# Start-up of a two-convolution kernel: band rows laid out in five parts, fills after conv 1's taps and of edges alone, conv 2's taps one step earlier

**Trace summary.** The page is one execution under the profiler, slowest core; times in us unless marked ns, Lnnn a source line. Parts: engine busy times, 40 slices in busy tenths (PEclk is TensorE's granted clock), DMA queues, the critical chain, the costliest instruction groups (busy, mean ns, idle before and its releaser), DMA issues.

```text
span 3184.0 us, 76492 instructions
## 1 busy us (share of the span) xinstructions
PE 2851.3 (90%) x28676; PEld 1805.6 (57%) x28676; DVE 2818.7 (89%) x5372; ACT 2161.2 (68%) x3969; POOL 2188.2 (69%) x2321
## 2 busy tenths in 40 slices
PE   0388999999999999999999999999999999999996
PEld 0155655565555655666665666655666665556663
DVE  3377999989999999999999999998999999999985
ACT  1175777777777776777777777776777776777771
POOL 3165767776777776777767677766777777777773
PEclk9898999999999999999999999999999999999997
DMA  3599888888888888888988888898888898888876
GB/s 89 139 237 232 234 233 232 233 228 224 229 234 232 240 236 216 238 231 232 243 223 237 227 239 236 231 241 223 226 230 244 231 237 227 232 237 227 241 174 174
DMA packets 966521, 712.45 MB, mean 224 GB/s; under 512 B 102918, under 2 KB 904710, under 8 KB 966086
## 3 DMA queue, kind: packets, MB, share of 16 engines
q1 hardware_dynamic: 511494, 383.52, 46.2%
q10 hardware_dynamic: 405504, 201.38, 22.3%
q0 software_dynamic: 49152, 122.65, 15.9%
HBM read 259.73 MB, written 220.81 MB: 151 GB/s over the span
## 4 chain that ended last, share of the span: by engine, by line
DVE 30%; POOL 22%; DMA 16%; issue 13%; PE 7%; ACT 6%; ACTq 3%; SPq 3%; DVEq 0%; POOLq 0%
POOL H L638 17%; DMA BT<-H 15%; DVE H L466 6%; DVE X L483 6%; DVE BT L506 5%; DVE BN L475 5%; PE PS L735 4%; PE PS L768 3%; POOL H L660 3%; ACTq L568 3%; ACT Z L557 2%; ACT H L554 2%; POOL BT L652 2%; SPq L268 2%; DVE TMP L429 1%
## 5 line engine op out<-in xcount | busy, mean ns | idle before, releaser
L735 PE MATMUL PS<-H,BAND 128*128 128x512 f16 x6912 | 1576.4, 388 | 79.4 <-DMA BAND<-rows 69.3
L735 PEld LDWEIGHTS PS<-H,BAND 128*128 128x128 f16 x6912 | 1019.6, 150 | 611.7 <-issue 100.1
L660 POOL TENSOR_TENSOR H<-Z,H 128x512 f16<-128x512 f32 x768 | 839.7, 1094 | 731.5 <-ACT Z L557 730.8
L768 PE MATMUL PS<-BT,BAND 118*32 118x512 f16 x21504 | 1258.2, 389 | 65.5 <-issue 37.2
L768 PEld LDWEIGHTS PS<-BT,BAND 118*32 118x32 f16 x21504 | 756.1, 132 | 521.8 <-issue 165.5
L554 ACT ACTIVATE H<-X,RB 128x512 f16<-128x512 f32 x768 | 619.4, 806 | 467.8 <-DVE H L466 439.2
L638 POOL TENSOR_SCALAR H<-X,RB 128x512 f16<-128x512 f32 x768 | 877.8, 1152 | 82.1 <-DVE RB L437 68.0
L506 DVE COPY BT<-BT 39x4256 f16<-39x4256 f16 x384 | 567.5, 1478 | 146.6 <-DMA BT<-H 136.8
L557 ACT ACTIVATE Z<-X,RB 128x512 f32<-128x512 f32 x768 | 615.5, 801 | 0.0
L537 ACT ACTIVATE Z<-X,RB 128x512 f32<-128x512 f32 x768 | 561.3, 802 | 30.4 <-issue 23.9
L580 ACT ACTIVATE DUMP<-X 128x512 bf16<-128x512 f32 x768 | 472.7, 617 | 149.2 <-DVE X L483 143.7
(11 more groups left out here) (48 smaller groups left out, 510.1 us busy)
## 6 DMA issues: line engine op xcount, KB each, us to landing
X<-in_x SPq DMA_DIRECT2D x768, 256.0 KB, 5.6
out_y<-X ACTq DMA_DIRECT2D x768, 256.0 KB, 6.6
BT<-H POOLq DMA_DIRECT2D x384, 162.1 KB, 5.2
BT<-H POOLq DMA_DIRECT2D x384, 149.6 KB, 5.2
BT<-H SPq DMA_DIRECT2D x576, 99.8 KB
BT<-H SPq DMA_DIRECT2D x384, 62.3 KB
BT<-H SPq DMA_DIRECT2D x192, 83.1 KB
rows<-v_all SPq DMA_DIRECT2D x8, 1638.0 KB, 11.2
```

What stands on the lines that cost most here:

```text
L660: g.tensor_tensor(part(H1, n, 1, img, O1, P1), Z[:, img, :].rearrange("p (c w) -> p c w", c=CC), part(H1, n, 0, img, O1, P1), ALU.subtract ...
L735: last = mm(PA[:, ch, :], band[:, j, ws, :], data[:, :, O1 - 1 + j:O1 - 1 + j + W], start=k == 0, stop=k == 3 * K1 - 1)
L768: last = mm(banks2(n)[b * BL:(b + 1) * BL, ch, :], band[:, j, :], rows, start=j == 0, stop=j == K2 - 1, tile_position=(0, b * BL))
```

**Starting point.**

| what | value |
|---|---|
| time, median of 3 runs | 3190.64 us (3185.75 to 3199.57) |
| the profiled execution: its time, its span | 3185.82 us, 3184.0 us |
| TensorE matmul (PE) busy | 2851.3 us (90%) |
| VectorE (DVE) busy | 2818.7 us (89%) |
| GpSimd (POOL) busy | 2188.2 us (69%) |
| ScalarE (ACT) busy | 2161.2 us (68%) |
| PE busy in tenths, 40 equal slices of the span | 0388999999999999999999999999999999999996 |
| DMA busy in tenths, the same slices | 3599888888888888888988888898888898888876 |
| TensorE clock granted, mean | 0.974 of full speed |

**Task.**

```python
def reference(x, L0_conv_k, L1_conv_weight):
    # L0_conv_k (384, 1, 3, 3), padding 1; L1_conv_weight (384, 1, 7, 7), padding 3
    x = x + _L0_conv_ref(_gn(x), L0_conv_k)        # depthwise 3x3
    x = x + _L1_conv_ref(_gn(x), L1_conv_weight)   # depthwise 7x7
    return x

def _L1_conv_ref(x, weight):
    w_sym = (weight + rot90(weight, 1) + rot90(weight, 2) + rot90(weight, 3)) * 0.25
    return _dwconv(x, w_sym, stride=1, pad=3)

def _gn(v, G=32, eps=1e-5):
    g = v.reshape(B_, G, C_ // G, H_, W_)
    m = jnp.mean(g, axis=(2, 3, 4), keepdims=True)
    s = jnp.var(g, axis=(2, 3, 4), keepdims=True)
    return ((g - m) / jnp.sqrt(s + eps)).reshape(v.shape)
```

**Patch.**

`rows1` is laid out by five DMAs instead of two: the first group's alone as before, and the other 31 groups' in four parts of 7, 8, 8 and 8 groups, issued in steps 0 to 3 behind the load of `x` of that step, where one DMA for all 31 stood ahead of the steps. The destination of these DMAs is spelled out with three dimensions. The loads of `x` move ahead of the conv 2 work in SyncE's step. The store of conv 2's vectors moves from step 0 to step 1, its first layout to step 2 with the others in steps 3 to 9 (before: steps 0 to 7), and the first two band loads of conv 2 three steps later. VectorE adds conv 2's rotated taps at step -2 and prepares them at step -1 (before: -1 and 0). GpSimd's large fills wait until conv 1's taps are prepared; of `H1` and `H2` only the edges are filled, no longer the whole tiles, and `BT` is filled at step 2 in place of step 1.

```diff
--- before.py
+++ after.py
@@ -42,6 +42,7 @@
 HIGH_LANDED = 16 * NB
 LOW_LANDED = 16 * NB * 2
 CUT = 4
+CUTS1 = 4
 ZS, WS = 64.0, 256.0
 EPS = 1e-5
 
@@ -215,7 +216,9 @@
 
             def cut1(g0, g1):
 
-                sp.dma_start(rows1[g0 * CPU_:g1 * CPU_],
+                first = rows1[g0 * CPU_:g0 * CPU_ + 1]
+                sp.dma_start(bass.AP(rows1.tensor, first.offset,
+                                     [[Q * CC * R1, (g1 - g0) * CPU_], [CC * R1, Q], [1, CC * R1]]),
                              bass.AP(v1_all.tensor, g0 * GC * V1 + (Q - 1) * CC * 2 * K1,
                                      [[CC * V1, (g1 - g0) * CPU_], [-CC * 2 * K1, Q], [1, CC * R1]])
                              ).then_inc(rows1_cut[g0 > 0], 16)
@@ -256,7 +259,7 @@
                     g = at(n - c) // GCH
                     if n >= GCH:
                         if n == GCH:
-                            sp.wait_ge(rows1_cut[1], 16)
+                            sp.wait_ge(rows1_cut[1], 16 * CUTS1)
                         wait_apart(sp, conv1_done, at(n) - CPU_ + 1)
                     elif n == 0:
                         sp.wait_ge(rows1_cut[0], 16)
@@ -269,18 +272,34 @@
                                      rows1[g * CPU_ + c, :, k0:k0 + (m1 - m0) * CC * 2 * K1]
                                      ).then_inc(band1_loaded[c], 16)
 
-                n = t
+                n = t + AHEAD
+                if real(n) and n >= AHEAD - 2:
+                    if n // CPU_ == RING - 1:
+
+                        sp.wait_ge(vectors_stored[0], 16)
+                        sp.wait_ge(vectors_stored[1], 16)
+                        sp.wait_ge(scales_summed, 2)
+                    if n >= BODY:
+                        wait_apart(sp, stored[n % BODY], (at(n - n % BODY) // BODY) * (16 * NI))
+                    load(n, at)
+
+                if 0 <= t < CUTS1:
+                    cut1(1 + t * (G - 1) // CUTS1, 1 + (t + 1) * (G - 1) // CUTS1)
+                if t == 1:
+                    sp.wait_ge(prep[1], PREP[1])
+                    sp.wait_ge(zeroed, 14)
+                    sp.dma_start(v2_all, v2_sb).then_inc(vectors_stored[1], 16)
+                if t == 2:
+                    sp.wait_ge(vectors_stored[1], 16)
+                    cut2(0, CUT)
+                if t == 3:
+                    sp.wait_ge(rows2_cut[0], 16)
+
+                n = t - 3 if t < GCH else t
                 if real(n) and n % GCH == 0:
                     g = at(n) // GCH
                     half = (n // GCH) % 2
-                    if n == 0:
-                        sp.wait_ge(prep[1], PREP[1])
-                        sp.wait_ge(zeroed, 12)
-                        sp.dma_start(v2_all, v2_sb).then_inc(vectors_stored[1], 16)
-                        sp.wait_ge(vectors_stored[1], 16)
-                        cut2(0, CUT)
-                        sp.wait_ge(rows2_cut[0], 16)
-                    elif n >= 2 * GCH:
+                    if n >= 2 * GCH:
                         if n == 2 * GCH:
                             sp.wait_ge(rows2_cut[1], (G // CUT - 1) * 16)
                         wait_apart(sp, conv2_done, at(n) - GCH)
@@ -289,19 +308,8 @@
                         sp.dma_start(BAND2[to:to + r1 - r0, half, :, :].rearrange("r c k -> r (c k)"),
                                      rows2[r0:r1, g, which * GC * B2:(which + 1) * GC * B2]
                                      ).then_inc(band2_loaded[half], 16)
-                if 0 < t < G // CUT:
-                    cut2(t * CUT, (t + 1) * CUT)
-
-                n = t + AHEAD
-                if real(n) and n >= AHEAD - 2:
-                    if n // CPU_ == RING - 1:
-
-                        sp.wait_ge(vectors_stored[0], 16)
-                        sp.wait_ge(vectors_stored[1], 16)
-                        sp.wait_ge(scales_summed, 2)
-                    if n >= BODY:
-                        wait_apart(sp, stored[n % BODY], (at(n - n % BODY) // BODY) * (16 * NI))
-                    load(n, at)
+                if 3 <= t < G // CUT + 2:
+                    cut2((t - 2) * CUT, (t - 1) * CUT)
 
                 n = t - 4
                 if real(n):
@@ -319,7 +327,6 @@
             sp.dma_start(v1_all, v1_sb).then_inc(vectors_stored[0], 16)
             sp.wait_ge(vectors_stored[0], 16)
             cut1(0, 1)
-            cut1(1, G)
             walk(sp, slot)
             for place in range(BODY):
                 sp.wait_ge(stored[place], NCH // BODY * 16 * NI)
@@ -513,10 +520,10 @@
                 if t > NCH + 1:
                     add_conv2(t - 6, at)
 
-                if t == -1:
+                if t == -2:
                     dve.wait_ge(taps_loaded[1], 16)
                     add_rotations()
-                if t == 0:
+                if t == -1:
                     prepare(1)
 
             walk(dve, slot)
@@ -544,7 +551,7 @@
                 rb = RB[:, 0, (n // CPU_) % 2]
                 if img == 0:
                     if n == 0:
-                        act.wait_ge(zeroed, 9)
+                        act.wait_ge(zeroed, 10)
                     if n >= 2:
                         wait_apart(act, conv1_done, at(n) - 1)
                 if real(n - 5):
@@ -620,11 +627,19 @@
             g.memset(ONES1[:], 1.0 / P).then_inc(zeroed, 1)
             g.memset(ONES2[:], 1.0 / (GC * P * W)).then_inc(zeroed, 1)
 
-            for whole in (BAND1[:], H1[:]):
-                g.memset(flat32(whole), 0.0).then_inc(zeroed, 1)
-            for whole in (H2[:], v2_sb, BAND2[:]):
-                g.memset(flat32(whole), 0.0).then_inc(zeroed, 1)
-            pool.wait_ge(zeroed, 12)
+
+            pool.wait_ge(prep[0], PREP[0])
+            g.memset(flat32(BAND1[:]), 0.0).then_inc(zeroed, 1)
+            edges1 = H1[:].rearrange("p a b c (i q) -> p (a b c i) q", q=P1)
+            g.memset(edges1[:, :, 0:O1], 0.0).then_inc(zeroed, 1)
+            g.memset(edges1[:, :, O1 + W:P1], 0.0).then_inc(zeroed, 1)
+            g.memset(flat32(v2_sb), 0.0).then_inc(zeroed, 1)
+            edges2 = H2[:].rearrange("p a b c l -> p (a b c) l")
+            g.memset(edges2[:, :, 0:NI * P2].rearrange("p x (i q) -> p x i q", q=P2)[:, :, :, 0:O2],
+                     0.0).then_inc(zeroed, 1)
+            g.memset(edges2[:, :, NI * P2:L2], 0.0).then_inc(zeroed, 1)
+            g.memset(flat32(BAND2[:]), 0.0).then_inc(zeroed, 1)
+            pool.wait_ge(zeroed, 14)
 
             def high_parts2(n, at):
 
@@ -666,7 +681,7 @@
                     gather_high(t - 4)
                 if real(t + 1):
                     low_parts1(t + 1, at)
-                if t == 1:
+                if t == 2:
 
                     pool.wait_ge(vectors_stored[1], 16)
                     g.memset(flat32(BT[:]), 0.0).then_inc(blocks_zeroed, 1)
```

More of the change, by code:

```diff
@@ L270, in slot @@
                                      ).then_inc(band1_loaded[c], 16)
-                n = t
-                if real(n) and n % GCH == 0:
-                    g = at(n) // GCH
-                    half = (n // GCH) % 2
-                    if n == 0:
-                        sp.wait_ge(prep[1], PREP[1])
-                        sp.wait_ge(zeroed, 12)
-                        sp.dma_start(v2_all, v2_sb).then_inc(vectors_stored[1], 16)
-                        sp.wait_ge(vectors_stored[1], 16)
-                        cut2(0, CUT)
-                        sp.wait_ge(rows2_cut[0], 16)
-                    elif n >= 2 * GCH:
[L284 to L291, removed]
-                if 0 < t < G // CUT:
-                    cut2(t * CUT, (t + 1) * CUT)
                 n = t + AHEAD
@@ L304, in slot @@
                     load(n, at)
+                if 0 <= t < CUTS1:
[10 more added lines that the diff above has]
+                n = t - 3 if t < GCH else t
+                if real(n) and n % GCH == 0:
+                    g = at(n) // GCH
+                    half = (n // GCH) % 2
+                    if n >= 2 * GCH:
+                        if n == 2 * GCH:
+                            sp.wait_ge(rows2_cut[1], (G // CUT - 1) * 16)
+                        wait_apart(sp, conv2_done, at(n) - GCH)
+                    for to, r0, r1, which in ((0, 0, WIN, 0), (AGAIN, 0, WIN, 1), (LOW1, 0, SPLIT, 0),
+                                              (LOW2, SPLIT, WIN, 0)):
+                        sp.dma_start(BAND2[to:to + r1 - r0, half, :, :].rearrange("r c k -> r (c k)"),
+                                     rows2[r0:r1, g, which * GC * B2:(which + 1) * GC * B2]
+                                     ).then_inc(band2_loaded[half], 16)
+                if 3 <= t < G // CUT + 2:
+                    cut2((t - 2) * CUT, (t - 1) * CUT)
                 n = t - 4
```

**Estimate beforehand.** Only the start could move, where one DMA queue sets the time; TensorE is 90% busy or more from about 300 us. 69 + 10 + 20 - 12 - 7 = 80 us off 3190.6 gave about 3110 us, range 3085 to 3135.

**Outcome.** New time over old: 0.9751, so faster.

The changed kernel takes 3117.18 us (median of 4 runs, 3105.53 to 3119.35) beside 3195.11 us for the kernel before: ratio 0.9751, 95% interval 0.9714 to 0.9788, or 77.9 us less. The profiled execution after took 3105.53 us with a span of 3103.7 us; it is the fastest of its four.

What follows compares the result with a forecast made beforehand.

Steps and rivals of the forecast that it cites:

- The first term: Start, conv 1's first matmul: moving the 31 groups' layout from in front of the first band load removes nearly all of 69 us.
- case of ending slower: Parts still on three engines hold x loads (64 us lost), steps 4 to 9 lose 20, other credits fail: about 3208 us; slower 0.02.
- the charge of 12 us: Start: the layout's bytes now travel while other transfers want the engines, about 0.20 of 62 us, 12 us given back.
- The second term: Start, VectorE's tap instruction: fills no longer hold it for 18.5 us, but loads of x then bound; 10 us credited.
- The third term: Conv 1 of chunk 2, waiting until 157 us: x loads first and conv 2's taps earlier gain 20 us.
- the 7 us for conv 2's late layouts: Conv 2's layouts come two steps later, beside its gathers, where the DMA share is already 0.99; 7 us given back.

**Why the prediction was right, and where its terms were off.**

The main cause of the 78 us is that the table of band rows for 31 groups is no longer written by one DMA of 93 rows. That DMA ran at a share of 0.20 of the 16 DMA engines, about three of them, at 69 GB/s, for about 70 us (an estimate: its 4743 KB at that rate), and it held back the transfers behind it on its queue. With the four smaller parts alone, left where the one DMA had stood, the engines' share was 0.80 at 277 GB/s, and the kernel took 3143.4 us beside 3193.6, 50.1 us less.

**The sum.** Forecast were 80 us off the start, 3110 us; measured were 77.9 us, 3117.2 us. In the traces the layout cost 59.8 us, the fills 14.1 and conv 2's order 21.5, together the 95 us by which conv 1 of the third chunk (step 2) starts earlier, where 69, 10 and 20 were credited; some 18 us of them are gone again in the medians, where 19 were charged. The direction, the stage and the size were right, but the terms were not: errors of both signs met, and that the sum came so close is in part luck.

**The first term, 69 us for the stall ahead of conv 1, named the wrong part of the edit as its cause.** The prediction took the layout's new place, behind the first band load, as what removes the stall. With the new place but still one DMA, the kernel took 3155.8 us, 38.6 more than the changed kernel: conv 1 started on time at 28.5 us, but step 3 at 117.7 in place of 74.7 us, because the loads of x behind the layout stood 72 us in the queue. With the parts but not the place, 50 us were gained; the new place then adds what is left of that stall, 9.7 us at the start of conv 1 (52.3 against 42.6 us, the start with the fills of before). The prediction had read the share of 0.20 as three engines and used it only for the charge and for its case of ending slower, in which the parts too run on three engines; it should have asked what the new row counts do to that share. (The 3208 us of that case do not come out of its terms, which give 3206 without the charge of 12 us and 3218 with it.)

**That the row count is what matters was tested, not only argued.** With the 3 and the 93 rows written as one DMA of 96 rows, in the old place, the layout took 19.6 us at a share of 0.89, and the kernel 3143.9 us beside 3192.6. The Trainium skill, "DMA: Bandwidth & Descriptors", section "Why a DMA increments its semaphore by 16 and not by 1", states that the number of engines is the largest up to 16 that divides the outermost dimension of both sides of the copy. By that rule 93 rows go on 3 engines, 96 on 16, and the parts of 21 and 24 rows on 7 and 12. The traces agree for three of these counts: 0.20 of 16 engines is 3.2; the parts of 24 rows, with 0.80 and 277 GB/s, have four times the share and the rate of the 93 rows; and 0.89 for the 96 rows is 14.2 on average with start and end counted in, 1.04 in mid-transfer. For the part of 21 rows no stretch is clean.

**The first term was also too large by about 9 us.** The prediction had the data of conv 1 ready early and the whole 69.3 us of TensorE's idle time due to the layout. But that time began at a small matmul for the statistics, at 33 us, and the data was not ready then: before the change, too, GpSimd's low part of the fourth image ends at 42.2 us, in the row below.

```profile
41.14 1.09 POOL L660 TENSOR_TENSOR H<-Z,H 128x512 f16<-128x512 f32 x1 [0.32 <-ACT Z L557]
```

With the fills of before in the changed kernel, the band is there early and conv 1 starts at 42.6 us, released by GpSimd's low parts. So the layout cost 102.4 - 42.6 = 59.8 us there. The idle time ahead of this instruction was more than removing its last releaser could give; the next one has to be read too.

**The second term, 10 us for the fills, was too small at the start.** There they cost 14.1 us (42.6 against 28.6 us with the fills of before put back in the changed kernel); in the medians that kernel took 9.3 us more, 3126.5 us, and the two intervals overlap. The tap instruction takes 18.46 us beside the fills and 0.26 without. The prediction expected the loads of x to hide some 8 of these 18 us; they hid about 4, because after the change VectorE takes their statistics as each lands. The Trainium skill, "SBUF — State Buffer", section "SBUF: two separate sides", states that VectorE in its two-port modes and GpSimd exclude each other from a shared pair of ports; the instruction's two durations agree with it, though no row shows in which mode it ran. The section has the loser wait for one whole instruction; here the wait lasted through five fills issued in a row, to 22.28 us, when the last ended at 22.22. As far as the rows can tell, most of this gain comes from filling late and little from filling edges alone: the late fills end at 16.9 us, GpSimd's first low part starts at 22.9 us for want of ScalarE's data, and the whole tiles would have added about 6 us of fills (an estimate from their 7.2 us before and 0.9 us for the edges). No run tests it.

**The third term, 20 us for conv 2's taps a step earlier and the loads of x ahead of conv 2's store and layout, held at the step it named.** Between steps 1 and 2 the gain grew from 74.1 to 95.6 us, 21.5 us. With that part put back in the changed kernel, step 2 came 21.4 us later, but the time was 26.9 us longer: two layouts in the same steps delayed the loads of x further (VectorE waited 71.1 us for them against 3.8). Parts of the edit depend on each other, so the times that single runs lose or gain do not add up to 78.

**Of the two charges, the 12 us for the layout's bytes did not show, and the 7 us for conv 2's late layouts were too few.** While the parts of the layout travel, in steps 0 to 3, no gain is lost: it is 73.8 us at step 0 and 96.4 at step 3. (The 62 us in that charge are how long the first band load stood in the queue; with the layout's own 70 us it would have been 14.) All of the loss that shows in the ramp, 12.7 us, comes in steps 9 and 10, beside the last of conv 2's late layouts: the gain falls from 100.9 to 88.2 us. With conv 2's order put back these two steps took 29.0 us, as before the change, instead of 41.6, and the crowding came earlier instead. What goes from 88 at step 11 to 82 at step 191 and to 77.9 in the medians is no larger than the 14 us between single runs, and its cause stays open.

**What to carry to other kernels.**

When a transfer takes long while the DMA share stands at a steady low value (here 0.20, about 3 of 16), ask first over how many engines it goes, and try another count in its outermost dimension (here 96 for 93) before moving the transfer elsewhere. Moving the slow transfer behind the first one that needed the queue only moved the stall, here by three steps, because later loads queued behind it. And an idle time says how long an engine waited, not what removing the last releaser gives: read what would have released it next.

**What the runs showed of the hardware that I had not expected.**

Three more rows made a layout about three and a half times as fast: 93 rows in one DMA moved at 69 GB/s, about 70 us for 4743 KB (an estimate from the two), and 96 rows at a mean of 276 GB/s in 19.6 us. From 69 GB/s at a share of 0.20 to 277 GB/s at 0.80, with the layout in four parts, the rate grew with the share in full; with the 96 rows it grew a little less, to 328 GB/s at 1.04, 4.8 times the rate for 5.2 times the share. And a DMA on few engines held back the queue that issues: the issue of four loads of x behind it took 72.19 us, in a stretch where the DMA engines were busy to a fifth. A VectorE instruction of 0.26 us took 18.46 us beside five GpSimd fills in a row, all of them and not one.
